# A cross-interaction tower: layer 0's high/low f32r split replaced by fp32 matmuls

## What was changed

All layer 0 tiles are one fp32 matmul each, as in supers 0 to 3. The high and low buffers, the copies and subtractions that fill them, and the split of the layer 0 weights are gone. The products of supers 4 and 5 are made in the block in which their tiles are multiplied, no longer a block ahead. Super 6's seven products move from GpSimd to VectorE.

```diff
-SPLIT_BUFFERS = 3
-EXACT_SUPERS = 4
 FIRST_TILES = [TILES, TILES, TILES, 3, 3, 3, 3]
 
-EARLY_POOL_PRODUCTS, LATE_POOL_PRODUCTS = 1, 6
-POOL_PRODUCTS = [EARLY_POOL_PRODUCTS, LATE_POOL_PRODUCTS]
+EARLY_POOL_PRODUCTS = 1
+POOL_PRODUCTS = [EARLY_POOL_PRODUCTS]
 ...
-        if _s >= EXACT_SUPERS:
-            SPLITS[_n] += _tiles
         if _s not in POOL_PRODUCTS:
-            PRODUCTS[_n - (_s >= EXACT_SUPERS)] += _tiles
-
-
-POOL_TILES = [[tile for tile in SPLITS[n] if tile[0] in POOL_PRODUCTS] for n in range(2, BLOCKS)] + [[], []]
+            PRODUCTS[_n] += _tiles
 ...
-                for s, t in POOL_TILES[n]:
-                    product(pool, s, t)
 ...
-            def tile_high(s, t):
-                u = TILES * s + t
-                v = u - TILES * EXACT_SUPERS
-                wait_product(act, s, t)
-                if v >= SPLIT_BUFFERS:
-
-                    act.wait_ge(l0_done, u - SPLIT_BUFFERS + 1)
-                nc.scalar.copy(pt_hi[v % SPLIT_BUFFERS][:, 0:COLS[s]], prod[s % 2][:, t, 0:COLS[s]])\
-                    .then_inc(hi_ready, 1)
 ...
-            act.wait_ge(w0_summed, 1)
-            nc.scalar.copy(w0_hi[0:K0, :], w0_sum[0:K0, :]).then_inc(w0_hi_ready, 1)
 ...
-            def tile_low(s, t):
-                u = TILES * s + t
-                v = u - TILES * EXACT_SUPERS
-                dve.wait_ge(hi_ready, v + 1)
-                if v >= SPLIT_BUFFERS:
-
-                    dve.wait_ge(l0_done, u - SPLIT_BUFFERS + 1)
-                n = COLS[s]
-                nc.vector.tensor_tensor(pt_lo[v % SPLIT_BUFFERS][:, 0:n], prod[s % 2][:, t, 0:n],
-                                        pt_hi[v % SPLIT_BUFFERS][:, 0:n].bitcast(f32), ALU.subtract)\
-                    .then_inc(lo_ready, 1)
 ...
-            dve.wait_ge(w0_hi_ready, 1)
-            nc.vector.tensor_tensor(w0_lo[0:K0, :], w0_sum[0:K0, :], w0_hi[0:K0, :].bitcast(f32),
-                                    ALU.subtract).then_inc(w0_lo_ready, 1)
 ...
-                lows = spread(SPLITS[n], 3)
-
-                early = [tile for tile in PRODUCTS[n] if tile[0] < EXACT_SUPERS]
-                late = spread([tile for tile in PRODUCTS[n] if tile[0] >= EXACT_SUPERS], 2)
-                early = spread(early, 4 if len(early) > 3 else 2) + [[], []]
+                early = spread(PRODUCTS[n], 4 if len(PRODUCTS[n]) > 3 else 2) + [[], []]
 ...
-                for tile in late[0]:
-                    product(dve, *tile)
 ...
-                for tile in late[1]:
-                    product(dve, *tile)
 ...
             def layer0_tile(s, t):
-                u = TILES * s + t
                 n = COLS[s]
                 x1, cols = x1_bank[s % 2][:, 0:n], slice(t * H, (t + 1) * H)
                 if t == 0 and s >= 2:
 
                     pe.wait_ge(z0_ready, s - 1)
-                if s < EXACT_SUPERS:
-                    wait_product(pe, s, t)
-                    last = nc.tensor.matmul(x1, w0_sum[0:K0, cols], prod[s % 2][:, t, 0:n],
-                                            start=(t == 0), stop=(t == TILES - 1))
-                else:
-                    v = u - TILES * EXACT_SUPERS
-                    pe.wait_ge(lo_ready, v + 1)
-                    terms = [(w0_hi, pt_hi), (w0_lo, pt_hi), (w0_hi, pt_lo)]
-                    for i, (w, x) in enumerate(terms):
-                        last = nc.tensor.matmul(x1, w[0:K0, cols], x[v % SPLIT_BUFFERS][:, 0:n],
-                                                start=(t == 0 and i == 0), stop=(t == TILES - 1 and i == 2))
+                wait_product(pe, s, t)
+                last = nc.tensor.matmul(x1, w0_sum[0:K0, cols], prod[s % 2][:, t, 0:n],
+                                        start=(t == 0), stop=(t == TILES - 1))
                 last.then_inc(l0_done, 1)
```

More of the change, by code:

```diff
@@ L97 @@
 MULTIPLY_AFTER = {1: [[5, 5, 6, 6, 7, 7, 7]], 2: [[4, 5, 6, 8], [2, 3, 5]], 3: [[5, 7], [2, 4, 6], [4, 6]]}
-PRODUCTS, SPLITS = ([[] for _ in range(BLOCKS)] for _ in range(2))
+PRODUCTS = [[] for _ in range(BLOCKS)]
 MULTIPLIES = [[[] for _ in range(CHUNKS)] for _ in range(BLOCKS)]
@@ L143, in dlrm_cin_tower @@
         w0_sum = sb("w0_sum", [P, TILES * H])
-        w0_hi, w0_lo = sb("w0_hi", [P, TILES * H], f32r), sb("w0_lo", [P, TILES * H], f32r)
         top1, top2, top3 = sb("top1", [P, 3, H1]), sb("top2", [P, H1 // P, H2]), sb("top3", [P, H2 // P])
@@ L157, in dlrm_cin_tower @@
         prod = [sb(f"prod{i}", [K0, TILES, MAX_COLS]) for i in range(2)]
-        pt_hi = [sb(f"pt_hi{i}", [K0, MAX_COLS], f32r) for i in range(SPLIT_BUFFERS)]
-        pt_lo = [sb(f"pt_lo{i}", [K0, MAX_COLS], f32r) for i in range(SPLIT_BUFFERS)]
         x1_hi = [sb(f"x1_hi{i}", [P, MAX_COLS], f32r) for i in range(2)]
@@ L196, in dlrm_cin_tower @@
         xs_ready, xs_stored = sem("xs_ready"), sem("xs_stored")
-        b16_ready, w0_summed, w0_hi_ready, w0_lo_ready = (
-            sem("b16_ready"), sem("w0_summed"), sem("w0_hi_ready"), sem("w0_lo_ready"))
+        b16_ready, w0_summed = sem("b16_ready"), sem("w0_summed")
         w1_hi_ready, w1_lo_ready = sem("w1_hi_ready"), sem("w1_lo_ready")
-        prod_ready, pool_prod_ready, hi_ready, lo_ready, l0_done = (
-            sem("prod_ready"), sem("pool_prod_ready"), sem("hi_ready"), sem("lo_ready"), sem("l0_done"))
+        prod_ready, pool_prod_ready, l0_done = sem("prod_ready"), sem("pool_prod_ready"), sem("l0_done")
         x1hi_ready, x1lo_ready, z0_ready = sem("x1hi_ready"), sem("x1lo_ready"), sem("z0_ready")
@@ L508, in _ @@
                 ends_super = n + 1 == FIRST_BLOCK[s + 1]
-                highs = spread(SPLITS[n], 3)
                 if n == LAG:
@@ L515, in _ @@
                     w1_high(4)
-                for tile in highs[0]:
-                    tile_high(*tile)
                 scale_chunk(n, 0)
-                for tile in highs[1]:
-                    tile_high(*tile)
                 scale_chunk(n, 1)
@@ L523, in _ @@
                     store_g(n - LAG)
-                for tile in highs[2]:
-                    tile_high(*tile)
                 scale_chunk(n, 2)
@@ L678, in _ @@
                     w1_low(4)
-                for tile in lows[0]:
-                    tile_low(*tile)
                 for tile in early[0]:
@@ L685, in _ @@
                     product(dve, *tile)
-                for tile in lows[1]:
-                    tile_low(*tile)
                 mac_chunk(n, 2)
-                for tile in lows[2]:
-                    tile_low(*tile)
                 for tile in early[2]:
@@ L801, in _ @@
                 if n == LAG:
-                    pe.wait_ge(w0_lo_ready, 1)
                     pe.wait_ge(diag_made, 6)
```

## What the kernel has to compute

```python
def _cin_layer(X0, Xi, W, b):
    Wr = W.reshape(H, F0_, Fi)
    return jnp.einsum('hjk,bjd,bkd->bhd', Wr, X0, Xi) + b[None, :, None]
Xi = X0                       # (B, 39, 16), gathered embeddings
for W, b in Ws:               # three layers, H = 128
    Xi = _cin_layer(X0, Xi, W, b)
    res.append(Xi.sum(axis=2))
...
h = jnp.concatenate([z, dense_ctx], axis=1)
h = jnp.maximum(h @ W_top1 + b_top1, 0.0)
h = jnp.maximum(h @ W_top2 + b_top2, 0.0)
y = h @ W_top3
```

## The kernel as it stood

| | us |
|---|---|
| time, median of 3 runs | 205.93 (205.49 to 206.01) |
| the profiled execution's own time | 205.73 |
| its span on the slowest core | 204.0 |
| TensorE busy in the span | 178.3 (87%) |
| VectorE busy | 156.1 (77%) |
| GpSimd busy | 149.9 (73%) |
| ScalarE busy | 123.3 (60%) |

### Its profile

One profiled execution on the slowest core, in us unless ns is written; L12 is line 12 of the kernel. 1 busy time (PEld: TensorE's weight loads), 2 busy tenths in 40 slices (PEclk: granted clock), 3 DMA queues, 4 the chain that ended last, 5 costly groups with the idle time before them and its releaser, 6 DMA issues.

```text
span 204.0 us, 3070 instructions; the slowest of 8 cores (201.4 to 204.0 us)
## 1 busy us (share of the span) xinstructions
PE 178.3 (87%) x795; PEld 135.8 (67%) x795; DVE 156.1 (77%) x403; ACT 123.3 (60%) x404; POOL 149.9 (73%) x149
## 2 busy tenths in 40 slices
PE   0098379989979997999999889999999999999995
PEld 0042367856747565878677658678787878877994
DVE  3234239689599989999999999999999998885000
ACT  2033028762565577768689638798778878885013
POOL 4778706898798888898989898689999759664000
PEclk9999757999999999999999999999999999999999
DMA  4774951532711641025995024982000000000000
GB/s 49 186 155 113 268 134 31 176 46 51 203 54 18 157 151 15 2 21 112 224 260 202 20 20 102 208 215 48 0 0 0 6 12 2 0 0 0 3 0 0
DMA packets 22376, 16.64 MB, mean 82 GB/s; under 512 B 12950, under 2 KB 20951, under 8 KB 22231
## 3 DMA queue, kind: packets, MB, share of 16 engines
q1 hardware_dynamic: 20983, 16.12, 32.4%
q0 software_dynamic: 1376, 0.33, 2.8%
HBM read 15.63 MB, written 0.49 MB: 79 GB/s over the span
## 4 chain that ended last, share of the span: by engine, by line
PE 38%; DVE 29%; issue 11%; DMA 10%; POOL 5%; SPq 4%; ACT 1%; DVEq 0%; POOLq 0%; ACTq 0%
PE t_bank L758 23%; DVE acc L608 11%; DVE pt_lo L574 7%; DMA prod<-x_columns 6%; PE g_bank L839 4%; DVE prod L223 4%; POOL emb L371 3%; DVE x L620 3%; DVE scaled L626 3%; PE x_bank L730 3%; DMA emb<-table,idx 2%; PE g_bank L775 2%; PE x_bank L737 2%; PE t_bank L824 2%; DMA x_columns<-emb 1%
## 5 line engine op out<-in xcount | busy, mean ns | idle before, releaser
L479 ACT ACTIVATE scaled<-t_bank,x_scale 128x128 f32<-128x128 f32 x320 | 90.4, 374 | 27.5 <-PE t_bank L758 25.8
L608 DVE SCALAR_TENSOR_TENSOR acc<-t_bank,x_scale,acc 128x128 f32<-128x128 f32 x256 | 71.8, 338 | 4.5 <-PE t_bank L758 3.8
L758 PE MATMUL t_bank<-w_hi,x_hi 128*128 128x512 f32 (+1 forms) x160 | 69.9, 437 | 2.7 <-ACT x_hi L465 1.3
L758 PE MATMUL t_bank<-w_hi,x_lo 128*128 128x512 f32 (+1 forms) x160 | 63.1, 395 | 0.5 <-DVE x_lo L581 0.5
L758 PE MATMUL t_bank<-w_lo,x_hi 128*128 128x512 f32 (+1 forms) x160 | 62.9, 393 | 0.0
L371 POOL DMA_INDIRECT emb<-table,idx x43 | 45.0, 1046 | 10.9 <-issue 10.2
L402 POOL TENSOR_TENSOR fold<-fold,scaled 128x512 f32<-128x512 f32 x30 | 42.0, 1401 | 4.3
L758 PEld LDWEIGHTS t_bank<-w_hi,x_hi 128*128 128x128 f32 x160 | 30.6, 191 | 11.4 <-DVE acc L608 3.6
L758 PEld LDWEIGHTS t_bank<-w_hi,x_lo 128*128 128x128 f32 x160 | 30.5, 191 | 7.8 <-DVE x_lo L581 1.3
L758 PEld LDWEIGHTS t_bank<-w_lo,x_hi 128*128 128x128 f32 x160 | 30.8, 192 | 5.8
L223 DVE TENSOR_TENSOR prod<-x_left,prod 120x384 f32<-120x384 f32 (+2 forms) x35 | 24.1, 717 | 7.3 <-DMA prod<-x_columns 5.2
(11 more groups left out here) (63 smaller groups left out, 164.1 us busy)
## 6 DMA issues: line engine op xcount, KB each, us to landing
prod<-x_columns SPq DMA_DIRECT2D x12, 240.0 KB
w<-w_t SPq DMA_DIRECT2D x1, 2496.0 KB
prod<-x_columns SPq DMA_DIRECT2D x12, 180.0 KB
g_all<-w_t SPq DMA_DIRECT2D x3, 512.0 KB
prod<-x_columns SPq DMA_DIRECT2D x6, 140.0 KB
prod<-x_columns SPq DMA_DIRECT2D x3, 280.0 KB
top<-w_top SPq DMA_DIRECT2D x1, 768.0 KB, 9.4
x_left<-x_columns SPq DMA_DIRECT2D x4, 180.0 KB
```

Of the source, the lines that this page charges most:

```text
L479: last = nc.scalar.activation(scaled[n % 2][a][:, i * H:(i + 1) * H], t_bank[(CHUNKS * n + c) % T_BANKS][:, i * H:(i + 1) * H], ACT.Copy, ...
L608: nc.vector.scalar_tensor_tensor(total, t_bank[(CHUNKS * n + c) % T_BANKS][:, x * H:(x + 1) * H], x_scale[:, n, j:j + 1], total if e >= CH ...
L758: last = nc.tensor.matmul(bank[:, 0:w], x[s % 2][:, cols], wt[:, fields], start=(i == 0), stop=(i == 2))
```

## A guess before measuring

VectorE was taken to bound 76 to 136 us and TensorE from 147 us on. Gains of 1.5 + 2.2 + 0.8 less 0.5 us gave 4.0 us won: 202.0 us, between 199.3 and 205.2.

## Measured

Faster: a run takes 0.83% less time than it did.

| | before | after |
|---|---|---|
| median, us | 205.94 (10 runs) | 204.38 (10 runs) |
| ratio to before | | 0.9917, 95% interval 0.9895 to 0.9939 |
| span of the profiled run's slowest core, us | 204.0 | 202.9 |
| TensorE / VectorE busy, us (core 7 before, core 5 after) | 178.3 / 156.1 | 178.5 / 145.8 |
| GpSimd / ScalarE busy, us (the same cores) | 149.9 / 123.3 | 138.3 / 114.7 |

What follows compares the result with a forecast made beforehand.

Steps and rivals of the forecast that it cites:

- VectorE sets the pace of the middle: From 76 to 136 us: VectorE, busy 30.00 and 29.59 us of two 30 us stretches, was taken as the limit.
- VectorE's demand falls by 5.8 us in a stretch of 30: Supers 4 and 5 each lose seven subtractions and gain nothing, so VectorE's demand drops 5.8 us, more than TensorE's slack.
- So TensorE becomes the limit: In both 30 us stretches from 76 to 136 us, TensorE was to set the pace, with demand of 28.6 us, perhaps 27.3.
- The gain of each stretch: From 76 to 136 us, each 30 us stretch was to win 1.4 to 2.7 us, carried to the end by TensorE.
- 1.5 us of gain: First 30 us stretch from 76 us: about 1.5 us won, all that GpSimd, busy 26.54 us and slowed by gathers, allows.
- The 2.2 us forecast for blocks 7 to 9: Second 30 us stretch, up to 136 us: 2.2 us won, within the 1.4 to 2.7 us expected of each.
- the 0.8 us between 136 and 147 us: Between the two stretches and TensorE's final stretch: another 0.5 to 1 us won, counted as 0.8 in the sum.
- The price of an fp32 tile, 0.12 us: On TensorE, each of 21 fp32 tiles costs 0.12 us more than a split one (0.87 against 0.75), 0.84 a super.

## Looking back

### Why the prediction was right in direction and wrong in size

**The main cause.** The change won 1.6 us (205.94 to 204.38, ratio 0.9917) because it takes subtractions off a VectorE that was busy without a gap through blocks 7 to 9, and held up inside its instructions by GpSimd's folds. There TensorE's marks are 30.1 us apart before and 28.6 after on cores that come to the end of block 3 equally late, at 73.5 us; on them no other stretch gave anything. With super 6 alone split, its products still on GpSimd, late cores took 27.9 to 28.6 us there, and with the products of supers 4 and 5 made a block ahead again 27.9 to 28.5: neither the moved nor the shifted products are the cause. That VectorE's limit was in good part waiting is shown by a cut of one of GpSimd's three folds of 512 columns to 8, in blocks 3 to 8 (part of the sums is then left out). The split kernel took 202.33 us with it and the fp32 kernel 202.54: with lighter folds, removing the split wins nothing that these runs resolve (ratios to the kernel before of 0.9876 and 0.9883, each within 0.5%).

**VectorE sets the pace of the middle: right in place, misread in kind.** The prediction took two stretches with VectorE busy for 30.00 and 29.59 of 30 us as its own work. From the end of block 6 to that of block 9 VectorE was indeed busy all the time, on all eight cores. But much of that was waiting inside instructions: an addition of 128 columns took 1.85 us and ended as a GpSimd fold ended, and takes 0.29 where GpSimd is not folding. With lighter folds, and all subtractions kept, blocks 7 to 9 took 26.7 to 27.7 us instead of 30.1 to 30.3. With super 3's gathers issued sooner and the folds whole, three cores of the split kernel took 28.4 to 28.5 us, with the same 77 VectorE operations: how these fall against the folds counts, and not only how many they are. The Trainium skill, GPSIMD Engine Reference, section 1 (Specifications), lists GpSimd's SBUF interfaces as "Shared with VectorE", with contention for VectorE instructions that have two SBUF inputs; the trace agrees: the stretched ones all have two SBUF inputs, while the multiply-adds on a PSUM bank stay at 338 to 340 ns in both kernels.

**VectorE's demand falls by 5.8 us in a stretch of 30: failed.** The subtractions were priced at their traced mean of 835 ns, waiting included. On core 5 VectorE's busy time fell by 0.8 us in blocks 4 to 6 and by 3.2 in blocks 7 to 9 (by 1.6 and 2.4 in the fixed stretches of 30 us). Over the whole span it fell by 6.4 us, from 152.2 to 145.8, though the subtractions had 17.6. The products of 384 columns took 10.6 us more, and the seven added ones are only 3.9 of these at their shortest, 0.55 us: the mean of one rose from 770 to 959 ns. Part of the waiting moved to the operations that stayed.

**So TensorE becomes the limit: only in part.** In blocks 7 to 9 on core 5 TensorE is busy for 27.5 of 28.6 us and VectorE for 26.9, so neither works without a break. An early core, with TensorE busy throughout, took 27.0.

**The gain of each stretch, read from one core and counted for the slowest: failed.** The traced core came to block 3's end at 71.4 us, took 29.5 us for blocks 4 to 6 and ended last. The cores that come at 73.5 us did not have these 2 us to give: they took 27.2 us, close to TensorE's pace, and went to 27.5, where 1.5 us of gain were forecast. After the change they are the last. For core 5 in both kernels: +0.13 us at the start, +0.35 in blocks 4 to 6, -1.56 in blocks 7 to 9, +0.43 in blocks 10 to 12, +0.06 in the rest, together -0.59 us. The slowest core of all went from 204.0 to 202.9 us. The 2.2 us forecast for blocks 7 to 9 came as 1.56; the 0.8 us between 136 and 147 us did not come.

**Early cores won what was forecast and more.** Cores that came to the end of block 3 at 67.6 to 69.8 us ended at 195.6 to 198.1 us, against 202.4 to 203.8 for such cores before. Part of it is the placement of the products: made a block ahead again, they cost early cores 3 us in blocks 4 to 6 (29.9 against 26.9 us) and the time nothing (203.39 us, ratio 0.9869). A time that is the slowest core's shows none of this.

**The price of an fp32 tile, 0.12 us: right.** In blocks 10 to 12, where TensorE hardly pauses on core 1 of either kernel, the split kernel took 26.20 us and the fp32 kernel 27.33, by the chain of work that ended last. The seven tiles at 0.65 instead of 0.53 us are 0.84 of the 1.13; a multiplication into g_bank that waits (0.78 for 0.54 us, with 0.05 idle ahead of it) is the rest. Where VectorE was the limit the price is hidden: three other cores of the split kernel took 28.0 to 28.1 us there, and the fp32 kernel 27.35 at most.

**The clock was not it.** Core 5, one of the two that end last, waits 3 us for super 3's columns and then has a mean granted clock of 0.79 from 60 to 68 us, between the levels of 1.2 and 2.4 GHz, after TensorE had stood idle. With that wait filled by multiplications the clock stayed at 1.00 and the time was 204.36 us against 203.87 without. The latest core then needed 28.95 us for blocks 4 to 6 instead of 27.5; what takes the time there is not shown. The same fall of the clock stands in the kernel before (0.80 on its core 5).

**What stays open.** Why a given core comes early or late to block 3 is not settled; issuing super 3's gathers sooner left one core of eight late (203.09 us, 200.56 to 204.48 in four runs). With the cut fold a core as late (73.4 us) needed 27.0 us for blocks 7 to 9 instead of 28.6, with TensorE busy throughout; what folds moved to another engine would give, and cost there, is not shown. The cut fold also shortens GpSimd's own chain. With four gathers added to that chain the core at 74.35 us lost nothing, those at 72.2 and 72.5 us lost 0.8 us in blocks 7 to 9: how much of such a core's time is the chain, and how much the waiting in VectorE, stays open.

### What to carry to other kernels

An engine that is busy for all of a stretch may be waiting inside its instructions: compare an operation's shortest and mean time, and look at what another engine ends at the moment when the long ones end. An operation taken off such an engine is worth its shortest time rather than its mean, as the wait in it can go to the next one. When the time is that of the slowest of several cores, do the sum on the core with the least slack, by marks of progress on every core and not by one core's trace; a change that helps only early cores moves the spans and not the time.

### What was not expected of the hardware

- Some of VectorE's operations with two SBUF inputs ended with GpSimd's folds: 1.85 and 1.46 us for an addition of 128 columns that otherwise takes 0.29. A gather on GpSimd did not stretch them (an addition of 0.29 us and a product of 0.55 us ran beside gathers at 83.68 and 84.96 us). The Trainium skill, Advanced Engine Details and Errata, section VectorE Performance Modes, says that the second VectorE port "is shared with GPSIMD"; these durations fit that.
- Late and early cores keep a fixed distance from GpSimd: from its last gather to the small network 69.4 or 64.8 us in the kernel after, each within 0.1 us over the eight cores.
- Four gathers more on GpSimd, some 5 us of its time, cost 0.5% against the kernel without them (ratio to before 0.9967, against 0.9903 and 0.9917), but brought all cores to 200.5 to 202.8 us.
